# One transformer layer in float32: q computed by feature, and the whole-array products of a tile regrouped

## The diff under test

q is now computed with features on partitions (`queries`), so that Silu writes it as qfeat, and qT and qR are read from that tile in SBUF; the four TensorE transposes of q and the wait of v on qR are gone. Every product of q has 128 columns instead of 512, and there are 32 of them (64 instructions) instead of 8 (16 instructions). The second half of the up product of a tile's first round moves from behind the state update of chunk 0 to before it; a quarter of q takes its place behind it, and chunk 1 has the other three quarters ahead of its update. Both down products of the left-over round come behind the update of chunk 1 (before: one on each side). In chunk 6 the first up product goes ahead of the transpose of d. On ScalarE one fin_yc moves from chunk 7 to chunk 0 of the next tile.

```diff
--- before.py
+++ after.py
@@ -122,7 +122,7 @@
 
         xt, xnT = sb("xt", D), sb("xnT", D)
         xn = dv = rT = sb("xn_dv_rT", D)
-        qtok = kn = thT = sb("q_kn_th", D)
+        qfeat = kn = thT = sb("q_kn_th", D)
         g1T = sb("g1T", P)
         bt, bx = sb("bt", H), sb("bx", P)
         etaR, etaM = sb("etaR", 16), sb("etaM", 2 * 32)
@@ -197,7 +197,7 @@
         norm_a = Steps(sem("norm_a"), "xn")
         prep_v = Each(sem, "prep_v", "kss qR kn d kR bx rR em er eM thR")
         prep_a = Each(sem, "prep_a", "xnT q ksq qT g1 beta BDk rT th")
-        prep_t = Each(sem, "prep_t", "xnT q k qT v kT2 kT1 g1 beta dT gate cen brow")
+        prep_t = Each(sem, "prep_t", "xnT q k v kT2 kT1 g1 beta dT gate cen brow")
         root_g = Steps(sem("root_g"), "kse rk")
         prep_g = Each(sem, "prep_g", "qb b1")
         diag_a = Steps(sem("diag_a"), "q0 q1")
@@ -467,12 +467,22 @@
                     pe.wait_ge(*prep_v.at("em", t - 1))
                 turn(PA[0], xn, prep_t.one("xnT"))
 
-            def prep_q(t, blocks=range(KD)):
+            def queries(b, blocks):
+
+                for m in blocks:
+                    for k in range(KD):
+                        for lo in HALVES:
+                            e = k * D + m * P
+                            ins = mm(b[lo, m * P:(m + 1) * P], Wq[:, e + lo.start:e + lo.stop],
+                                     xnT[:, k * P:(k + 1) * P], start=(k == 0), stop=(k == KD - 1),
+                                     skip_group_check=True)
+                if 3 in blocks:
+                    ins.then_inc(*prep_t.one("q"))
+
+            def prep_q(t, blocks=range(4)):
                 if 0 in blocks:
                     pe.wait_ge(*prep_a.at("xnT", t))
-                ins = proj(PA[0][:, :], Wq, D, blocks)
-                if KD - 1 in blocks:
-                    ins.then_inc(*prep_t.one("q"))
+                queries(PA[0], blocks)
 
             def prep_beta(t):
 
@@ -484,7 +494,7 @@
                 if early(t):
                     if 0 in blocks:
 
-                        pe.wait_ge(*(prep_a.at("rT", t - 1) if t > 1 else prep_v.at("qR", 0)))
+                        pe.wait_ge(*(prep_a.at("rT", t - 1) if t > 1 else prep_a.at("q", 0)))
                     ins = proj(G[:, :], Wk, D, blocks)
                 else:
                     pe.wait_ge(*prep_a.at("q", t))
@@ -492,13 +502,6 @@
                 if KD - 1 in blocks:
                     ins.then_inc(*prep_t.one("k"))
 
-            def prep_qT(t):
-
-                pe.wait_ge(*prep_a.at("q", t))
-                if begun(t - 3):
-                    pe.wait_ge(tail_v.sem, tail_v.at("x1", t - 3))
-                turn(PA[1], qtok, prep_t.one("qT"))
-
             def prep_v_early(t, blocks):
                 if 0 in blocks:
 
@@ -511,13 +514,16 @@
                 if last:
                     proj(PA[1][:, :], Wv, D, (3,)).then_inc(*prep_t.one("v"))
                 else:
-                    pe.wait_ge(*prep_v.at("qR", t))
+                    if begun(t - 3):
+                        pe.wait_ge(tail_v.sem, tail_v.at("x1", t - 3))
                     proj(PA[1][:, :], Wv, D, (0, 1, 2))
 
             def prep_kT(t):
                 pe.wait_ge(*prep_v.at("d", t))
                 if early(t):
                     turn(Y[1], kn, prep_t.one("kT2"))
+                    if begun(t - 3):
+                        pe.wait_ge(tail_v.sem, tail_v.at("x1", t - 3))
                 turn(PA[1], kn, prep_t.one("kT1"))
 
             def prep_dT(t):
@@ -718,16 +724,22 @@
                         if 0 in ffn:
                             ffn_g(*ffn[0])
                             ffn_u(*ffn[0], 0)
+                            if prep:
+                                ffn_u(*ffn[0], 1)
                     if j == 1:
                         if t == 0:
                             prep_q(1, (0, 1, 2))
                         elif early(t + 1):
                             prep_q(t + 1, (2, 3))
                             prep_k(t + 1, (0,))
+                        elif prep and 0 in ffn:
+                            prep_q(t + 1, (1, 2, 3))
                         elif prep:
                             prep_q(t + 1)
                         for p, r in left_over(t, s, h):
-                            ffn_down(p, r, 0)
+                            if not prep:
+                                ffn_down(p, r, 0)
+                                ffn_down(p, r, 1)
                     if j == 2:
                         if s and is_pair(h - 1):
                             pair_xT(h - 1)
@@ -758,10 +770,11 @@
                         if 2 in ffn:
                             ffn_g(*ffn[2])
                     if j == 6:
+                        if 2 in ffn:
+                            ffn_u(*ffn[2], 0)
                         if prep and not early(t + 1):
                             prep_dT(t + 1)
                         if 2 in ffn:
-                            ffn_u(*ffn[2], 0)
                             ffn_u(*ffn[2], 1)
                         if early(t + 1):
                             prep_cen(t + 1)
@@ -783,14 +796,17 @@
                     if j == 0 and t == 0:
                         prep_xnT(1)
                     if j == 0 and 0 in ffn:
-                        ffn_u(*ffn[0], 1)
+                        if prep:
+                            prep_q(t + 1, (0,))
+                        else:
+                            ffn_u(*ffn[0], 1)
                     if j == 1:
                         if t == 0:
                             prep_q(1, (3,))
                         for p, r in left_over(t, s, h):
-                            ffn_down(p, r, 1)
-                    if j == 2 and prep:
-                        prep_qT(t + 1)
+                            if prep:
+                                ffn_down(p, r, 0)
+                                ffn_down(p, r, 1)
                     if j == 3 and 1 in ffn:
                         ffn_u(*ffn[1], 1)
                     if j == 4 and prep and not early(t + 1):
@@ -819,19 +835,17 @@
                 pe.wait_ge(s_wv, 16)
                 proj(Y[1][:, :], Wv, D).then_inc(*prep_t.one("v"))
                 pe.wait_ge(s_wq, 16)
-                proj(G[:, :], Wq, D, (0, 1))
+                queries(G, (0, 1))
                 pe.wait_ge(*prep_v.at("kn", 0))
                 turn(PA[0], kn, prep_t.one("kT2"))
                 turn(PA[1], kn, prep_t.one("kT1"))
                 pe.wait_ge(*prep_v.at("d", 0))
                 turn(U4, dv, prep_t.one("dT"))
-                proj(G[:, :], Wq, D, (2, 3)).then_inc(*prep_t.one("q"))
+                queries(G, (2, 3))
                 pe.wait_ge(*prep_v.at("bx", 0))
                 fixed(Y[0][:, 0:P], C_REP, bx[:, :], prep_t.one("brow"))
                 pe.wait_ge(*prep_a.at("rT", 0))
                 fixed(Y[1][:, :], C_CEN, rT[:, :], prep_t.one("cen"))
-                pe.wait_ge(*prep_a.at("q", 0))
-                turn(G, qtok, prep_t.one("qT"))
                 pe.wait_ge(s_small, 16 * 6)
                 pe.wait_ge(s_pad, 4)
                 gate_out(U4)
@@ -857,7 +871,7 @@
                 act.wait_ge(*prep_t.at("q", t))
                 if begun(t - 1):
                     act.wait_ge(*prep_v.at("thR", t - 1))
-                fn(qtok[:, :], PA[0][:, :], ACT.Silu).then_inc(*prep_a.one("q"))
+                fn(qfeat[:, :], PA[0][:, :], ACT.Silu).then_inc(*prep_a.one("q"))
 
             def take_g1(b):
                 fn(g1T[0:DG, 0:64], b[0:DG, 0:64], ACT.Copy)
@@ -878,12 +892,12 @@
                     act.wait_ge(*prep_v.at("rR", t - 1))
                 fn(dv[:, :], (G if early(t) else PA[0])[:, :], ACT.Square).then_inc(*prep_a.one("ksq"))
 
-            def prep_qT(t, s, b=PA[1]):
-                act.wait_ge(*prep_t.at("qT", t))
+            def prep_qT(t, s):
+                act.wait_ge(*prep_a.at("q", t))
                 for a in range(2):
                     for gp in range(2):
                         ins = fn(qT[s][64 * a:64 * a + 64, 256 * gp:256 * gp + 256],
-                                 b[64 * gp:64 * gp + 64, 256 * a:256 * a + 256], ACT.Copy)
+                                 qfeat[64 * gp:64 * gp + 64, 256 * a:256 * a + 256], ACT.Copy)
                 ins.then_inc(*prep_a.one("qT"))
 
             def prep_BDk(t, s, a):
@@ -1029,6 +1043,7 @@
             def drain(t):
                 n, p = NT - 1, LAST
                 if t == NT:
+                    fin_yc(2 * (p - 2) + 1, 1)
                     post_qsq(n, n % 2)
                     ffn_fh(p - 1, 1)
                     ffn_silu(p - 1, 2)
@@ -1070,6 +1085,7 @@
                             chunk_q(t + 1, 0, o)
                     if j == 0 and t == 0:
                         x_norm(1)
+                        act.wait_ge(*prep_v.at("qR", 0))
                         act.wait_ge(*prep_t.at("gate", 0))
                         fn(thT[:, :], U4[:, :], ACT.Tanh, scale=0.5).then_inc(*prep_a.one("th"))
```

(17 more changed lines are left out.)

## The computation

```python
q = jax.nn.silu(x @ Wq).reshape(B, T, H, Dh)
k = (x @ Wk).reshape(B, T, H, Dh)
k = k * jax.lax.rsqrt(jnp.sum(k * k, -1, keepdims=True) + EPS)
v = (x @ Wv).reshape(B, T, H, Dh)
beta = jax.nn.sigmoid(x @ Wbeta) * 2.0
# per chunk (step of the scan):
kh = jnp.einsum('bchd,bhde->bche', ki, S)
...            # v_new from kh by a layer norm and its gradient
qh = jnp.einsum('bchd,bhde->bche', qi, S) - jnp.einsum('bhcs,bshe->bche', A, v_new)
o = qi + _ln(qh, w, b)
S = S - jnp.einsum('bchd,bche->bhde', ki * ei[..., None], v_new)
# after the scan: gate, rms norm, @ Wo; then with x + layernorm(...) :
gate = jax.nn.silu(_quantized_matmul(x, gate_w, gate_scale))
up = _quantized_matmul(x, up_w, up_scale)
return _quantized_matmul(gate * up, down_w, down_scale)
```

## The kernel as it stood

| what | value |
|---|---|
| PE (TensorE matmul) busy | 794.7 us, 90% |
| DVE (VectorE) busy | 677.3 us, 77% |
| ACT (ScalarE) busy | 496.8 us, 56% |
| POOL (GpSimd) busy | 481.2 us, 54% |
| chain that ended last, PE's share | 58%; L632 18%, L426 15%, L665 8% |
| PE busy in slices of 22 us, from 44 to 177 us | 14.4 to 17.2 us |
| the same, from 177 to 287 us | 17.7 to 20.2 us |
| the same, from 287 to 774 us (slices of 22 to 23) | 20.6 to 22.4 us |
| granted clock in the last of these stretches | 1.00 |
| q projection of one tile (L426, at 434.31 us) | 3.56 us to the next product |
| chunk 1 of one tile: L560 begins / VX written | 433.82 / 436.86 us |
| the same chunk: q begins / ends, L583 begins | 434.31 / 437.87, 439.01 us |

### Its profile

The page is one execution under the profiler, slowest core; times in us unless marked ns, Lnnn a source line. Parts: engine busy times, 40 slices in busy tenths (PEclk is TensorE's granted clock), DMA queues, the critical chain, the costliest instruction groups (busy, mean ns, idle before and its releaser), DMA issues.

```text
span 884.5 us, 23061 instructions
## 1 busy us (share of the span) xinstructions
PE 794.7 (90%) x8364; PEld 560.3 (63%) x8364; DVE 677.3 (77%) x2704; ACT 496.8 (56%) x1328; POOL 481.2 (54%) x848
## 2 busy tenths in 40 slices
PE   8877777698989999999999999999999999978896
PEld 4453444456567666667676676766676767766795
DVE  3778887887877887778787878778777878767444
ACT  2776675767557665655656475656565564623331
POOL 5455756575555656556565546565655646445300
PEclk9998899898989999999999999999999999979998
DMA  8012121211211001000100010000100010001000
GB/s 274 25 50 60 38 60 37 61 37 37 61 37 37 2 2 49 2 25 3 49 2 26 1 38 14 26 1 2 50 2 26 2 49 2 2 1 48 1 25 24
DMA packets 16721, 28.48 MB, mean 32 GB/s; under 512 B 3520, under 2 KB 3520, under 8 KB 16608
## 3 DMA queue, kind: packets, MB, share of 16 engines
q1 hardware_dynamic: 16608, 27.02, 10.0%
HBM read 22.82 MB, written 4.19 MB: 31 GB/s over the span
## 4 chain that ended last, share of the span: by engine, by line
PE 58%; DVE 16%; POOL 10%; ACT 8%; issue 6%; SPq 1%; DMA 1%; POOLq 0%; DVEq 0%; ACTq 0%
PE bank L632 18%; PE bank L426 15%; PE bank L665 8%; PE bank L583 3%; POOL rho L1188 3%; PE bank L440 3%; PE bank L608 3%; PE bank L560 2%; ACT BDk L901 2%; PE bank L569 2%; PE bank L591 2%; DVE work L1500 2%; DVE f L1582 1%; PE bank L454 1%; DVE work L1504 1%
## 5 line engine op out<-in xcount | busy, mean ns | idle before, releaser
L1188 POOL TENSOR_TENSOR rho<-sy,cst 128x2 f32<-128x2 f32 x128 | 89.7, 701 | 233.8 <-DVE sy L1473 233.8
L583 PEld LDWEIGHTS bank<-VX,BDkR 128*64 128x64 f32 x1024 | 44.6, 138 | 84.7 <-issue 39.2
L1516 DVE TENSOR_TENSOR SQ<-SQ,bank 128x128 f32<-128x128 f32 x128 | 36.7, 286 | 76.8 <-PE bank L583 75.8
L583 PE MATMUL bank<-VX,BDkR 128*64 128x64 f32 x1024 | 56.3, 231 | 35.4 <-DVE VX L1509 35.2
L956 ACT ACTIVATE qhR<-bank 128x64 f32<-128x64 f32 x128 | 28.2, 221 | 100.7 <-PE bank L591 100.1
L915 ACT ACTIVATE BDkR<-kR,cst 128x128 f32<-128x128 f32 x256 | 81.4, 397 | 0.0
L665 PE MATMUL bank<-DW,fh 128*128 128x512 f32 x188 | 80.4, 427 | 0.6 <-DVE fl L1589 0.6
L901 ACT ACTIVATE BDk<-bank 32x256 f32<-32x256 f32 x124 | 46.5, 375 | 54.7 <-DVE kR L1415 46.1
L665 PE MATMUL bank<-DW,fl 128*128 128x512 f32 x188 | 75.3, 400 | 0.0
L1495 DVE SCALAR_TENSOR_TENSOR work<-work,rho,rR 128x32 f32<-128x32 f32 x256 | 53.1, 248 | 26.4 <-POOL rho L1188 26.3
L569 PE MATMUL bank<-SQ,BDq 128*64 128x32 f32 x1024 | 54.0, 226 | 17.7 <-ACT qhR L956 16.5
(11 more groups left out here) (170 smaller groups left out, 2159.8 us busy)
## 6 DMA issues: line engine op xcount, KB each, us to landing
xt<-in_x SPq DMA_DIRECT2D x16, 256.0 KB, 2.8
x<-in_x SPq DMA_DIRECT2D x16, 256.0 KB, 2.8
out<-x SPq DMA_DIRECT2D x16, 256.0 KB, 2.1
yb<-in_gate_w SPq DMA_DIRECT2D x12, 256.0 KB, 2.8
yb<-in_up_w SPq DMA_DIRECT2D x12, 256.0 KB, 2.7
yb<-in_down_w SPq DMA_DIRECT2D x12, 256.0 KB, 2.7
Wk<-in_wk SPq DMA_DIRECT2D x1, 1024.0 KB, 6.6
Wv<-in_wv SPq DMA_DIRECT2D x1, 1024.0 KB, 8.7
```

The source lines that it names most:

```text
L583: ins = mm(dS[p, e], bdkr[:, gh, j % 4, p], VX[:, e], start=True, stop=True, skip_group_check=True)
L1188: tt(dst, src, cst[:, C_NH:C_NH + n], ALU.pow).then_inc(*one)
L1516: tt(S, S, dS.rearrange("p (g e) -> p g e", e=DH), ALU.add).then_inc(*scan_v.one("S"))
```

## On the chip

The edit saved 1.5% of the run time.

The changed kernel took 874.25 us (median of 4 runs, 873.76 to 877.42) against 888.09 us for the kernel before beside it (886.08 to 890.05): ratio 0.985, 95% interval 0.982 to 0.987, 13.8 us less. The profiled execution took 873.76 us, its span is 872.0 us.

The account below looks back on a forecast made before the run. From 287 to 774 us TensorE's own instruction list was taken to set the time. 16 us from nine bound tiles plus 2 us from two ahead, less 3 us for waits, made 15 us less: 871.5 us, range 864 to 881.

Parts of the forecast that it names:

- The transpose of d behind an up product: Chunk 6: the transpose of d waits for ScalarE's bt in 12 tiles; an up product ahead covers it, 0.6 us a tile.
- The transposes of q: Between state products: the four take 0.90 us where the step would be about 0.2 us without them, 0.7 us a tile.
- The short products: q on TensorE: 64 instructions of 128 columns take 3.72 us against 3.56 us now, 0.16 us more a tile.
- that they would run as fast as the gate's: q's short products; counter-case: weight loads don't overlap, 1.5 us more a tile, with chunk 1 waiting 0.8 us, about 892 us.
- The stretches of whole-array products: Up and down products in one piece: each drops one whole-array stretch of about 0.33 us, another 0.66 us a tile.
- just fits: Chunk 1: three quarters of q take 2.7 us, and VX was there 3.0 us after the state read began.
- both waits, on VX and on qh: Chunk 1 gets short, ScalarE has BDq, Silu and qh's copy before the next read; 3 us taken off for such waits.
- 1.8 us a tile in nine tiles: Nine tiles fully bound by TensorE: net saving of 1.8 us a tile, 16 us.
- 2 us in the two tiles ahead of them: The two tiles ahead of the nine bound ones: perhaps half the saving, 2 us.

## Afterwards

### Why the prediction came out right, and what in it was wrong

The forecast was 871.5 us, from 864 to 881, against 886.6 us. Measured: 874.25 us, 13.8 us less than the 888.09 us of the kernel before beside it, where 15 us were forecast. Direction, size and place (the tiles in which TensorE's own list sets the time, called bound here) were right. The sum was not: terms that were too large stood against one that was missing, and that the total came so close is luck. Without the missing term, with that one ScalarE instruction in its old place, the changed kernel took 880.63 us, 8.4 us less than before, just inside the range.

**The main cause is two waits of TensorE for ScalarE that are gone, and one of them was not in the sum.** In the bound tiles a tile got 1.1 us shorter; the two waits are 0.94 us of it. From the start of tile 5 to that of tile 15 the kernel gained 10.6 us; with only the one removed it gained 4.9 us, with only the other 4.7 us.

The one that was not in the sum is made by the second fin_yc of a pair of tiles, a ScalarE instruction that centres a finished tile and that the change moves. It stood ahead of the copy of qh (the result of TensorE's read of the state with q; the next such read waits until ScalarE has copied it out of its bank) at the end of every odd tile and waited there for GpSimd; TensorE waited 0.81 us for that copy at the start of the next tile. With fin_yc alone moved behind it, the kernel took 882.96 us against 889.00, 6.0 us less, and chunk 0 of the even tiles fell from 8.63 to 7.63 us, 0.5 us a tile on average. (A chunk is the stretch from one read of the state to the next, eight to a tile.) The prediction listed the diff's products and left out its line on ScalarE, though the timeline that it read had the 0.81 us wait in it.

**The transpose of d behind an up product: right, a little smaller.** This is the other half of the main cause. The transpose waited for bt, a ScalarE copy, and the change puts a feed-forward product in front of it. Forecast were 0.6 us a tile, the whole wait. With this order alone the kernel took 5.6 us less (883.04 against 888.60) and chunk 6 fell by 0.44 us. The product that needs rT, ScalarE's result from that later transpose, starts about 0.2 us later behind its neighbour than it did.

**The transposes of q: 0.7 us forecast, 0.25 found, and in odd tiles nothing.** The step that failed was to take as the gain all but 0.2 of the 0.90 us between the products on either side. Behind a state update TensorE is not free to go on at once: VectorE must first add the update to the state. With nothing between, the read began 0.65 us after the start of the update's last group of products, where 0.2 was assumed. So the transposes covered some 0.45 us of a wait. In odd tiles the 0.24 us was lost again one chunk later, where the feed-forward products wait for xl, an input that VectorE writes. With q by feature and nothing else, the kernel took 884.67 against 888.60 us, but in the bound tiles it gained only 0.09 us a tile. The short products cost 0.06 us a tile more in chunk 1, against 0.16 forecast; that they would run as fast as the gate's was right.

**The stretches of whole-array products: the price was right, the gain was not there.** The change puts the two halves of an up product together, and those of a down product, so that TensorE goes from half-array to whole-array products and back two times less in a tile. Once there and back costs 0.36 us, where the prediction had 0.33 (its own rows, 0.90 less 0.2 less 0.35, give 0.35): with only the down product whole, chunks 0 and 1 took 14.23 us, against 14.59 to 14.60 with neither. The Trainium skill, "TensorEngine Tiling (Array Packing)", Key Properties, says that a change of tiling mode drains TensorE; the trace agrees so far as it shows a cost at such a change, that 0.36 us. But the two together gained less than one of them. Chunk 1 had become short: it has 2.8 us of q ahead of the update, and VX, which the update needs from VectorE, came 3.3 us after the chunk's read began in an even tile, where the prediction had 3.0 and "just fits". There the update began 0.05 us after VX was written, and four odd tiles waited about 0.25 us each for it (1.0 us in tiles 6 to 14, none before). And in the even tiles the read of qh waits for ScalarE's BDq and Silu, 0.34 us a tile in chunk 2. With the up product back in two pieces and the down product left whole, the kernel was 4.8 us faster than as changed (870.43 us, against 875.22 beside it), some 3 us of it in tiles 5 to 14. The prediction named both waits, on VX and on qh, and took off 3 us for them, 0.27 us a tile. Of the two stretches' 0.66 us that would leave 0.39; under 0.1 us a tile was left. The waits were the right ones and were priced at less than half of what they took.

In the bound tiles the parts add up so, in us a tile: fin_yc 0.50, the transpose of d in chunk 6 0.44, q by feature 0.09, both regroupings 0.06, together 1.1, which is what the distance of the output products gives (288.2 us for six tiles before, 281.6 after). In the nine tiles 6 to 14 this is 10.3 of the 12.5 us by which the profiled execution got shorter; 0.6 us was gained ahead of them and 1.6 us in the last tile and behind it. The whole times of fin_yc alone, the order of chunk 6 alone and q by feature alone add up to 15.5 us, which agrees within their intervals. Forecast were 1.8 us a tile in nine tiles, 2 us in the two tiles ahead of them (less than 0.6 came), less 3 us.

Whether the copy of qh should stand ahead of BDq and Silu in ScalarE's list was tested once, in chunk 1 of every tile: the even tiles gained 0.24 us and the odd ones lost 0.78, since the transposes of the pair then waited for their input (877.62 us, 2.4 more than the changed kernel beside it). A list order that serves both parities was not tried.

### What to carry to other kernels

When an engine is bound by its list, price an instruction by what the next one would do without it: work behind a product that starts another engine is partly free cover for that engine's answer, and taking it away only uncovers the wait. Read every line of the diff, on every engine, against the waits of the trace; one moved instruction on an engine at 56% was worth 0.50 us a tile, and the new way to compute q with both regroupings, on the engine at 90%, 0.15. When two moves lean on the same slack (here chunk 1), measure them one at a time: the down product whole gained 0.36 us a tile, the up product whole 0.18, the two together under 0.1. And cut the windows that you compare at the same piece of work, not at the same time.

### What the runs showed of the hardware

- Going from half-array to whole-array products and back cost 0.36 us beyond the products themselves, the same in even and odd tiles (chunks 0 and 1 together: 14.60 and 14.59 us with one stretch more, 14.23 with one less).
- q in 64 instructions of 128 columns took 3.69 us, against 3.63 us in 16 of 512, though each loads weights of its own: four times the loads for 2% more time.
- From the start of a state update's last group of products (0.38 us) to the read of the new state 0.65 us pass when nothing stands between; the add of 128x128 on VectorE (0.29 us) ends 0.14 us ahead of that read.
